# A new instruction order on all engines for a one-layer vision tower, from its first layer norm to its first experts

## What was changed

No operation is added to or taken from the computation. The order of the instruction lists changes on TensorE, VectorE, ScalarE and GpSimd: both halves' first layer norm and rotation are issued ahead of the first softmax; the second half's scores stand between the pieces of the first half's softmax; the first half's contexts and projection stand behind the first flips of the second half. The splits of the first four experts' weights move from the end of attention to the start (ScalarE) and between the rotations and softmax windows (GpSimd). Around the second layer norm and the hand-written experts the order changes too. Some PSUM banks, and the waits that guard them, change with it, and some functions now issue one piece per call.

```diff
-        MEAN_BANKS, VAR_BANKS, RS_BANKS = (0, 0, 2, 6), (1, 1, 3, 7), (0, 0, 2, 4)
+        MEAN_BANKS, VAR_BANKS, RS_BANKS = (0, 0, 2, 4), (1, 1, 3, 5), (0, 0, 2, 4)
...
+        PROJECT_BANK, LOGIT_BANK = 4, 6
...
-            pe.wait_ge(idle_ready, 1)
-            keep_clock(WARM_UP, 0)
-            embed(0, em_in, range(KP))
-            embed(1, em2_in, range(0, 1))
-            pe.wait_ge(cst_in, 16)
-            pe.wait_ge(h_ready, 2 * MC)
-            mean(0, 0)
-            embed(1, em2_in, range(1, 2))
-            pe.wait_ge(d_ready, 1)
-            query_key(0, 0, 0)
-            variance(0, 0)
-            query_key(0, 0, 1)
-            spread_rs(0, 0)
-            query_key(0, 1, 0)
-            query_key(0, 1, 1)
-            embed(1, em2_in, range(2, KP))
...
-            scores(0, 0, 0)
-            scores(0, 0, 1)
-            pe.wait_ge(h_ready, 3 * MC)
-            pe.wait_ge(table_ready, 2)
-            pe.wait_ge(rst_ready, 1)
-            mean(0, 1)
-            scores(0, 1, 0)
-            scores(0, 1, 1)
-            pe.wait_ge(d_ready, 2)
-            query_key(1, 0, 0)
-            scores(0, 2, 0)
-            scores(0, 2, 1)
-            query_key(1, 0, 1)
-            variance(0, 1)
-            turn(0, 0)
-            turn(0, 1)
-            spread_rs(0, 1)
-            turn(0, 2)
-            pe.wait_ge(table_ready, 4)
-            pe.wait_ge(rst_ready, 2)
-            query_key(1, 1, 0)
-            query_key(1, 1, 1)
-            turn(0, 3)
-            flip(0, 0, 2)
-            values(0)
-            values(1)
-            flip(0, 2, 4)
-            scores(1, 0, 0)
-            scores(1, 0, 1)
-            flip(0, 4, 7)
-            scores(1, 1, 0)
-            scores(1, 1, 1)
-            flip(0, 7, NF)
-            scores(1, 2, 0)
-            scores(1, 2, 1)
-            context(0, 0)
-            turn(1, 0)
-            turn(1, 1)
-            context(0, 1)
-            turn(1, 2)
-            project(0, 4)
-            pe.wait_ge(h2_ready, MC)
-            mean(1, 0)
-            turn(1, 3)
-            flip(1, 0, 2)
-            variance(1, 0)
-            flip(1, 2, 5)
-            spread_rs(1, 0)
-            flip(1, 5, NF)
-            context(1, 0)
-            context(1, 1)
...
-            project(1, 0)
-            pe.wait_ge(xhi_ready, 1)
-            pe.wait_ge(xlo_ready, 1)
-            pe.wait_ge(h2_ready, 2 * MC)
...
+            pe.wait_ge(idle_ready, 1)
+            keep_clock(WARM_UP, 0)
+            embed(0, 0)
+            embed(0, 1)
+            embed(0, 2)
+            embed(0, 3)
+            embed(0, 4)
+            embed(0, 5)
+            embed(1, 0)
+            embed(1, 1)
+            mean(0, 0)
+            embed(1, 2)
+            embed(1, 3)
+            variance(0, 0)
+            embed(1, 4)
+            embed(1, 5)
+            spread_rs(0, 0)
+            query_key(0, 0, 0)
+            query_key(0, 0, 1)
+            mean(0, 1)
+            query_key(0, 1, 0)
+            query_key(0, 1, 1)
+            variance(0, 1)
+            query_key(1, 0, 0)
+            query_key(1, 0, 1)
+            spread_rs(0, 1)
+            scores(0, 0, 0)
+            scores(0, 0, 1)
+            query_key(1, 1, 0)
+            scores(0, 1, 0)
+            scores(0, 1, 1)
+            query_key(1, 1, 1)
+            scores(0, 2, 0)
+            scores(0, 2, 1)
+            values(0, 0)
+            turn(0, 0)
+            values(0, 1)
+            turn(0, 1)
+            scores(1, 0, 0)
+            turn(0, 2)
+            turn(0, 3)
+            scores(1, 0, 1)
+            flip(0, 0)
+            flip(0, 1)
+            scores(1, 1, 0)
+            flip(0, 2)
+            flip(0, 3)
+            values(1, 0)
+            scores(1, 1, 1)
+            flip(0, 4)
+            flip(0, 5)
+            scores(1, 2, 0)
+            scores(1, 2, 1)
+            flip(0, 6)
+            flip(0, 7)
+            turn(1, 0)
+            flip(0, 8)
+            turn(1, 1)
+            turn(1, 2)
+            values(1, 1)
+            turn(1, 3)
+            flip(0, 9)
+            flip(1, 0)
+            flip(1, 1)
+            context(0, 0)
+            flip(1, 2)
+            flip(1, 3)
+            context(0, 1)
+            flip(1, 4)
+            flip(1, 5)
+            flip(1, 6)
+            flip(1, 7)
+            project(0)
+            flip(1, 8)
+            flip(1, 9)
+            mean(1, 0)
+            context(1, 0)
+            context(1, 1)
+            variance(1, 0)
+            project(1)
+            spread_rs(1, 0)
             mean(1, 1)
-            gate_up(0, 0, 0, 0, None)
-            variance(1, 1)
-            gate_up(1, 1, 0, 1, None)
-            spread_rs(1, 1)
             logits(0)
             keep_clock(TAIL_FILL // 2, 7)
+            variance(1, 1)
+            gate_up(0, 0, 0, 0, None)
+            spread_rs(1, 1)
+            gate_up(1, 1, 0, 1, None)
             logits(1)
             gate_up(2, 2, 0, 0, 1)
             gate_up(3, 3, 0, 1, 2)
-            down(0, 0, 0, 0, start=True)
-            down(1, 1, 1, 0)
-            pe.wait_ge(xhi_ready, 2)
-            pe.wait_ge(xlo_ready, 2)
             gate_up(0, 0, 1, 0, 3)
             gate_up(1, 1, 1, 1, 4)
             gate_up(2, 2, 1, 0, 5)
-            pe.wait_ge(sig_ready, 1)
+            down(0, 0, 0, 0, start=True)
+            down(1, 1, 1, 0)
             down(2, 0, 2, 1, start=True)
-            pe.wait_ge(gu_ready, 6)
-            keep_clock(1, 2)
-            pe.wait_ge(comb_ready, 1)
-            for i in range(NT):
-                mm = nc.tensor.transpose(ps[0:E, 2 + i // 4, (i % 4) * PAIR:(i % 4 + 1) * PAIR], g_cw[:, i, :],
-                                         ident[0:PAIR, 0:PAIR])
-            mm.then_inc(combT_done, 1)
+            turn_combine()
             down(3, 1, 3, 1)
-            pe.wait_ge(combT_ready, 2)
-            pe.wait_ge(gu_ready, 7)
-            for t in range(2):
-                mm = nc.tensor.matmul(ps[:, t, 0:TH], ident[0:E, 0:1].broadcast_to([E, 128]), cT[:, half(t)],
-                                      start=True, stop=True)
-            mm.then_inc(row_done, 1)
+            first_row()
             gate_up(3, 3, 1, 1, None)
...
@@ VectorE @@
-            softmax_top(1, 2)
-            softmax_bottom(1, 1)
-            centre(1, 0)
-            softmax_top(1, 3)
-            softmax_bottom(1, 2)
-            softmax_bottom(1, 3)
-            deviation(1, 0)
-            flip_copy(1, 3)
-            normalise(0)
-            flip_copy(1, 5)
-            flip_copy(1, 7)
-            split_x(0)
-            flip_copy(1, 9)
-            context_add(1, 0)
-            context_add(1, 1)
...
+            embed(0)
+            centre(0, 0)
+            deviation(0, 0)
+            embed(1)
+            tables(0)
+            shuffle(0, 0)
+            cosine(0, 0)
+            centre(0, 1)
+            rotated_queries(0)
+            shuffle(0, 1)
+            spread_even(0)
+            deviation(0, 1)
+            cosine(0, 1)
+            rotated_keys(0)
+            shuffle(1, 0)
+            tables(1)
+            score_copy(0, 0, 0)
+            cosine(1, 0)
+            score_copy(0, 0, 1)
+            rotated_queries(1)
+            score_copy(0, 1, 0)
+            score_copy(0, 1, 1)
+            spread_even(1)
+            shuffle(1, 1)
+            score_copy(0, 2, 0)
+            score_copy(0, 2, 1)
+            cosine(1, 1)
+            rotated_keys(1)
+            softmax_top(0, 0)
+            softmax_bottom(0, 0)
+            softmax_top(0, 1)
+            score_copy(1, 0, 0)
+            softmax_bottom(0, 1)
+            softmax_top(0, 2)
+            softmax_top(0, 3)
+            score_copy(1, 0, 1)
+            softmax_bottom(0, 2)
+            flip_copy(0, 3)
+            softmax_bottom(0, 3)
+            score_copy(1, 1, 0)
+            score_copy(1, 1, 1)
+            flip_copy(0, 5)
+            score_copy(1, 2, 0)
+            score_copy(1, 2, 1)
+            flip_copy(0, 7)
+            softmax_top(1, 0)
+            softmax_bottom(1, 0)
+            softmax_top(1, 1)
+            softmax_top(1, 2)
+            softmax_bottom(1, 1)
+            softmax_bottom(1, 2)
+            flip_copy(0, 9)
+            softmax_top(1, 3)
+            softmax_bottom(1, 3)
+            flip_copy(1, 3)
+            context_add(0, 0)
+            flip_copy(1, 5)
+            context_add(0, 1)
+            flip_copy(1, 7)
+            residual(0)
+            flip_copy(1, 9)
+            centre(1, 0)
+            context_add(1, 0)
+            context_add(1, 1)
+            deviation(1, 0)
+            residual(1)
+            normalise(0)
             centre(1, 1)
+            split_x(0)
             deviation(1, 1)
+            gate_times_up(0, 0, 0)
             normalise(1)
-            gate_times_up(0, 0, 0)
             gate_times_up(1, 1, 1)
             split_x(1)
             route_groups()
-            route_masked()
```

(208 more changed lines are left out.)

164 lines of the change are left out of this document (25 added, 139 removed).

## The program it belongs to

```python
h = tokens(x, W, b, class_token, pos_embedding)          # (16, 37, 256)
h = h + attention(layernorm(h), w_q, w_k, w_v, w_o, rel_emb)
h = h + ffn(layernorm(h), gate_w, gate_bias, w_gate, w_up, w_down, sh_gate, sh_up, sh_down)

# attention: 16 heads of 16, rotary q and k, causal
scores = einsum('bhqd,bhkd->bhqk', q, k) + einsum('bhqd,qkd->bhqk', q, rel)
attn = softmax(where(causal, scores, NEG_INF))
ctx = einsum('bhqk,bhkd->bhqd', attn, v) + einsum('bhqk,qkd->bhqd', attn, rel)
out = ctx @ w_o.T

# ffn: 32 routed experts (4 of 8 groups, then top 8), 2 shared ones, inner width 128
s = sigmoid(h @ gate_w.T)
combine = topk_weights(s, gate_bias)                      # (592, 32)
routed = einsum('tei,ehi->th', silu(g) * u * combine[:, :, None], w_down)
shared = silu(h @ sh_gate.T) * (h @ sh_up.T) @ sh_down.T
```

## The kernel as it stood

| | before |
|---|---|
| median of 3 runs | 275.04 us (272.5 to 275.36) |
| the profiled execution | 275.31 us |
| its span on the core | 272.9 us |
| TensorE matmuls busy | 255.2 us (94%) |
| VectorE busy | 147.9 us (54%) |
| ScalarE busy | 118.1 us (43%) |
| GpSimd busy | 89.5 us (33%) |
| mean granted TensorE clock | 0.975 |

### Its profile

How to read it: one execution, slowest core, us unless ns; L and a number is a source line. 1 busy time by engine, 2 the same in 40 slices (tenths; PEclk the granted TensorE clock), 3 DMA queues, 4 the chain that set the end, 5 groups by cost and what they waited for, 6 DMA issues and landing times.

```text
span 272.9 us, 6479 instructions
## 1 busy us (share of the span) xinstructions
PE 255.2 (94%) x2192; PEld 234.6 (86%) x2192; DVE 147.9 (54%) x338; ACT 118.1 (43%) x250; POOL 89.5 (33%) x106
## 2 busy tenths in 40 slices
PE   8999989998588997899999999999999999999994
PEld 6777776776376796789999999999999999999994
DVE  0258488657642288656545545455454554545534
ACT  1012454742653452444545345454454544544430
POOL 1513024301409140454333333333333333333330
PEclk9999999999777997999999999999999999999999
DMA  7950000310003000058635535445453544533002
GB/s 249 350 214 22 25 22 14 68 27 0 2 0 118 0 2 1 0 189 290 181 116 139 167 121 167 120 141 165 120 166 122 138 169 122 168 119 86 4 0 89
DMA packets 13685, 28.75 MB, mean 105 GB/s; under 512 B 1446, under 2 KB 3910, under 8 KB 13670
## 3 DMA queue, kind: packets, MB, share of 16 engines
q1 hardware_dynamic: 12068, 26.39, 31.8%
q10 hardware_dynamic: 1601, 2.16, 2.4%
HBM read 27.26 MB, written 0.68 MB: 102 GB/s over the span
## 4 chain that ended last, share of the span: by engine, by line
PE 75%; DVE 9%; issue 9%; POOL 3%; ACT 2%; DVEq 0%; POOLq 0%
PE ps L553 39%; PE ps L564 19%; PE ps L365 3%; PE ps L350 2%; POOL yb L1241 2%; PE ps L359 2%; PE ps L408 2%; PE ps L485 1%; PE ps L320 1%; PE ps L342 1%; PE ps L474 1%; PE ps L455 1%; PE ps L573 1%; DVE st_mx L749 1%; DVE sc L743 1%
## 5 line engine op out<-in xcount | busy, mean ns | idle before, releaser
L1272 POOL TENSOR_TENSOR ac<-gu,cb 128x296 f32<-128x296 f32 x68 | 58.2, 857 | 111.8 <-DVE gu L875 107.1
L553 PE MATMUL ps<-xhi,whi 128*128 128x296 f32 x272 | 82.2, 302 | 1.7 <-DVE gu L875 1.7
L553 PE MATMUL ps<-xlo,whi 128*128 128x296 f32 x272 | 81.8, 301 | 0.0
L553 PE MATMUL ps<-xhi,wlo 128*128 128x296 f32 x272 | 81.6, 300 | 0.0
L875 DVE TENSOR_TENSOR gu<-sg,ps 128x296 f32<-128x296 f32 x68 | 31.1, 460 | 48.9 <-ACT sg L1154 45.3
L553 PEld LDWEIGHTS ps<-xhi,whi 128*128 128x128 f32 x272 | 51.8, 190 | 2.5 <-issue 2.3
L1154 ACT ACTIVATE sg<-ps 128x296 f32<-128x296 f32 x68 | 28.2, 418 | 56.5 <-PE ps L553 55.5
L553 PEld LDWEIGHTS ps<-xlo,whi 128*128 128x128 f32 x272 | 51.9, 191 | 0.1
L553 PEld LDWEIGHTS ps<-xhi,wlo 128*128 128x128 f32 x272 | 51.7, 190 | 0.0
L801 DVE TENSOR_TENSOR wlo<-wst,whi 128x768 fp32r<-128x768 f32 x30 | 29.3, 978 | 25.6 <-ACT whi L1083 25.6
L564 PE MATMUL ps<-ahi,whi 128*128 128x296 f32 x136 | 40.9, 300 | 1.1 <-POOL alo L1281 1.1
(11 more groups left out here) (104 smaller groups left out, 271.6 us busy)
## 6 DMA issues: line engine op xcount, KB each, us to landing
wst<-wexp SPq DMA_DIRECT2D x34, 384.0 KB, 4.0
cb<-combine SPq DMA_DIRECT2D x31, 296.0 KB, 3.6
wat<-wattn SPq DMA_DIRECT2D x4, 256.0 KB, 8.6
em<-emb ACTq DMA_DIRECT2D x3, 272.0 KB, 4.6
em<-emb SPq DMA_DIRECT2D x3, 272.0 KB, 4.8
ve<-rel_v ACTq DMA_DIRECT2D x1, 592.0 KB
out<-oT SPq DMA_DIRECT2D x2, 296.0 KB, 2.4
ve<-vt SPq DMA_DIRECT2D x4, 128.0 KB
```

Source lines behind the costliest of these rows:

```text
L553: mm = nc.tensor.matmul(ps[:, 2 * pair + mat, 0:TH], w[:, slot, a:a + 128], x[:, m, half(t)], start=(k == 0), stop=(k == 3 * MC - 1))
L1272: nc.gpsimd.tensor_tensor(ac[:, r, :], gu[:, r if place is None else place, :], cb[:, slot, half(t)], ALU.mult).then_inc(act_ready, 1)
```

## Timing with the edit

Faster: a run takes 4.5% less time than it did.

| | before | after |
|---|---|---|
| median time | 275.18 us (4 runs, 272.5 to 275.36) | 262.42 us (4 runs, 261.44 to 265.53) |
| ratio of the times | | 0.955, 95% interval 0.946 to 0.964 |
| the profiled execution, and its span | 275.31 us, 272.9 us | 261.44 us, 259.1 us |
| mean granted TensorE clock in the profiled execution | 0.975 | 1.000 |

The change makes the kernel 12.8 us faster. The ratio leaves out the one execution that was over 1.5% slower than the fastest of its kernel, the one of 265.53 us.

What follows compares the result with a forecast made beforehand. Ahead of the expert loop TensorE was taken to bound the kernel, below its peak, with VectorE as partner. The sum -3.5 - 2 - 1.7 + 2.2 = -5.0 us led from 275.04 to 270.0 us, range 264.5 to 276.0.

Steps and rivals of the forecast that it cites:

- the waits taken back: From 50.3 to 89.0 us, around the second softmax: of TensorE's 4.55 + 2.94 us idle, about 3.5 us come back.
- the clock taken back: From 72.0 to 89.0 us, TensorE's granted clock of 0.72 costs up to 4.8 us; about 2 us come back.
- the charge of 2.2 us for the last norm: Second layer norm: the first half's ends after the second half's projection, so expert products no longer fill the last; 2.2 us lost.
- VectorE's relief: First softmax: with both rotations done early, VectorE has less to do beside it; second softmax starts some microseconds sooner.
- The 1.7 us wait ahead of the routing: First experts: VectorE's gate-times-up products 2 and 3 move ahead of group masking, removing TensorE's 1.7 us wait for one.
- The weight splits: Ahead of the first expert: early splits bring nothing, as GpSimd's last part already ended before its start at 90.88 us.
- The other side: Softmax, turns and rotations stay one VectorE chain, the end loses its filler: about 278 us; slower by over 1%: 0.15.

## Review

### Why the prediction was right in direction and wrong in size

The forecast was 270 us, 5 us faster; the kernel took 262.42, outside the range of 264.5 to 276. The steps that failed are three terms of the sum: the waits taken back (3.5 us in the forecast, 5.9 in the profile), the clock taken back (2 us in the forecast, between 2.7 and 6.8 by what follows), and the charge of 2.2 us for the last norm, which did not come.

The main cause of the measured outcome is the mixing of the two halves between the first softmax and the second half's flips: with the old order put back from the first softmax to the second norm, and the early rotation, the early splits and the new routing order kept, the kernel took 276.78 us instead of 262.42. It works in two ways. TensorE's idle time from 20 us to the start of the second half's context fell from 7.86 to 1.97 us, and the falls of its clock to half, 13.7 us in all in the old kernel, were gone in the profiled execution. The two parts of the mixing share the gain in proportions that are known only roughly. With only the second half's scores put back behind the first softmax the kernel took 265.43 us, of which 1.8 us show ahead of the second context. With only the first half's contexts put back ahead of the second half's flips the two fastest executions took 268.93 and 271.28 us.

- **The waits ahead of the second context.** The prediction took 3.5 us back out of 7.5 us of idle time between 50.3 and 89 us. Up to the second context the profile shows 5.9 us back out of 7.86. The mechanism was right, the size too small: I assumed that half would stay, while the wait for ScalarE's copies of the flips, the largest one, fell from 3.7 to 0.3 us because contexts and the projection now stand between the flips.
- **The clock.** The prediction took 2 us back out of 4.8, and gave no term to the third fall, at about 105.5 to 109 us, though the stretch from 98.6 us showed a mean clock of 0.87. All three falls were gone in the profiled execution, worth at most 6.8 us. How much clock alone gives in the old order was measured by filling the waits of the old kernel with idle matmuls: 270.62 against 273.33 us, 2.7 us, and 4.1 us between the profiled executions. The error was to treat waits and clock as separate: in the old kernel TensorE was busy 1.50 of the 3.90 us around the start of the first fall, and with those waits filled, 3.72 of 3.90, the clock stayed up. The Trainium skill's page "TensorE: Matmul & The Clock Gate" tells in the section "A second HAM failure mode: psum-queue depth-cycling" of a bf16 kernel in which short idle times between groups of matmuls were frequent enough that the clock went up and down. The trace of this float32 kernel agrees: no single wait from 50 us to the first fall was longer than 1.8 us.
- **VectorE's relief.** The prediction's reason for the early rotation was that VectorE would have less to do beside the first softmax. It had no less: from 34.2 to 50.3 us, the window of the first softmax before, it was busy 13.48 us before and 14.02 after, though the two kernels do not stand at quite the same work there. Nor did the early rotation help alone: with it and the old middle TensorE waited 1.8 and 1.7 us for VectorE's sums in the first softmax, and the kernel was 1.1% slower than before. The rotation's products had been a filler. That the second half's scores fill the place, which the prediction said too, is what held. The Trainium skill's page "Perfetto Trace Analysis", section "Optimization Strategy", says that a kernel whose most-contended engine changes over time may gain from interleaving those stretches. The trace agrees: before, from 68.0 to 71.9 us, in the second softmax, VectorE was busy 3.29 of 3.90 us and TensorE 1.50, and from 72 to 89 us, in flips, contexts and projection, TensorE was busy 14.06 of 17.00 us and VectorE 5.70.
- **The 1.7 us wait ahead of the routing.** Predicted to go; 1.3 us of it stayed, and another of 1.3 us for the combine weights came. Still, with the old routing order alone put back the kernel took about 1.2 to 1.9 us more at nearly equal clock, partly because a 1.1 us wait for GpSimd's low part comes back, of which the prediction said nothing. These are few executions, and the intervals of the two kernels overlap.
- **The charge of 2.2 us for the last norm**, whose filler products had moved. It did not come. From the second context to the turn of the combine weights, behind which the loop over the experts begins, the changed kernel takes 30.62 us, of which about 1.4 us is work that stood earlier before. The kernel with the old middle, which also keeps the old order of the norm, but the new routing takes 29.59 us there. On equal work both take about the same. Logits and two idle matmuls fill the norm in place of expert products.
- **The weight splits** bring nothing, as predicted: with them back in their old place the kernel took 262.31 us.
- **The other side**, one long chain that leaves the clock low for the last norm, at about 278 us. The kernel with the early rotation and the old middle came near that number, 276.78 us, but not on that path: its clock fell in the first softmax and beside the second half's flips, and stayed at 1.00 through the last norm, whose filler it kept.

The sum as the traces show it: 5.9 us of waits ahead of the second context and 3.3 us of shorter busy time at the higher clock make about 9.2 us; about 3.4 us from there to the turn of the combine weights; 1.2 us at the first down products behind it. That is 13.8 us of span. In the old kernel with its waits filled the first of these stretches gave back 1.5 us and the second 2.6 us. So most of the 3.4 us can be had by the clock alone, and most of the 9.2 us cannot. That the new order by itself keeps the clock up there is not shown: the changed kernel with only its weight splits put back had a fall in that stretch, from about 75 to 79 us, in its profiled execution.

### What to carry to other kernels

When two independent halves pass through stages bound by different engines, look for what stands in TensorE's list beside each wait. An early start of one stage can leave a hole where it stood: without the mixing that fills the hole, it made this kernel slower. And count a stretch of many short waits twice, once as idle time and once as the half clock that may follow: fill them with useful work, or with idle matmuls, to see how much of it is clock. A fall of the clock costs less than its length suggests where TensorE would have waited anyway: 4.1 us of span came back by filling, of 6.8 us at most.

### What the runs showed of the hardware

The falls of the clock differ between executions of one program. The kernel before ran at mean clocks of 0.975 to 0.987 in seven further executions, and its spans went from 272.7 down to 270.2 us; the kernel after ran at 0.997 to 1.000 in its two fastest executions, at 0.991 in one of 263.40 us and at 0.978 in one of 265.53 us. The kernel before with its waits filled by 16 idle matmuls, at 1.000 in each of four executions, spread over only 0.33 us (270.55 to 270.88). So part of the run-to-run spread of these kernels is whether a wait was followed by a fall of the clock.

How busy TensorE was just before does not settle it. The kernel with the first half's contexts put back ahead of the second half's flips has the order of the changed kernel up to 43.5 us. Its profiled execution was as busy there, 2.66 against 2.67 us of 3.50, and its clock fell at about 43.8 us all the same. The first number behind the comma is TensorE's busy time, the third from the end the granted clock:

```profile
40.00:43.50 3.50, 2.66 (x50) 2.40 (x48) 2.50 (x8) 2.34 (x7) 0.68 (x2) 1.00 0.26 62
43.50:50.70 7.20, 7.20 (x67) 6.04 (x67) 4.27 (x11) 4.06 (x8) 2.10 (x4) 0.53 0.13 28
```

The changed kernel in the same windows:

```profile
40.00:43.50 3.50, 2.67 (x49) 2.47 (x48) 2.45 (x8) 2.04 (x7) 0.68 (x2) 1.00 0.22 54
43.50:50.70 7.20, 7.20 (x106) 5.91 (x105) 6.11 (x16) 5.14 (x13) 3.30 (x6) 1.00 0.15 31
```

Why the clock fell in one and not in the other, these runs do not show.
